# Expert rows added in DRAM by accumulating indirect DMAs

**Profiler page.** The page is one execution under the profiler, slowest core; times in us unless marked ns, Lnnn a source line. Parts: engine busy times, 40 slices in busy tenths (PEclk is TensorE's granted clock), DMA queues, the critical chain, the costliest instruction groups (busy, mean ns, idle before and its releaser), DMA issues.

```text
span 321.0 us, 6381 instructions
## 1 busy us (share of the span) xinstructions
PE 270.3 (84%) x1759; PEld 195.9 (61%) x1760; DVE 219.0 (68%) x668; ACT 158.4 (49%) x502; POOL 171.9 (54%) x212
## 2 busy tenths in 40 slices
PE   4799998879999895979698599999999999990830
PEld 4654486725565563656246388888888888860620
DVE  1587498969989899896189236666666666660680
ACT  2412188688887864863240145555555555520040
POOL 8500004686556437777778116666665655662780
PEclk9999999999999999999799789999999999995785
DMA  8999990000000000299995515544444444302951
GB/s 228 331 348 285 195 173 7 0 0 3 0 4 2 2 0 16 63 358 329 279 329 206 146 41 144 153 134 130 134 130 116 139 137 116 82 0 95 354 166 43
DMA packets 41767, 43.48 MB, mean 135 GB/s; under 512 B 5475, under 2 KB 39567, under 8 KB 41744
## 3 DMA queue, kind: packets, MB, share of 16 engines
q1 hardware_dynamic: 37184, 34.75, 40.2%
q0 software_dynamic: 4560, 8.44, 7.9%
HBM read 29.47 MB, written 17.76 MB: 147 GB/s over the span
## 4 chain that ended last, share of the span: by engine, by line
PE 55%; DVE 18%; POOL 10%; issue 6%; DMA 5%; ACT 2%; SPq 1%; POOLq 0%; DVEq 0%
PE bank L707 18%; PE bank L721 9%; POOL sorted_rows L1322 8%; PE bank L604 6%; PE bank L694 4%; PE bank L497 4%; PE bank L615 2%; PE bank L545 2%; PE bank L714 2%; PE bank L634 2%; DVE negmax L953 2%; DMA region_q<-in_ctx_dram 2%; DVE ssum L956 2%; DVE big L860 2%; DVE res L1084 1%
## 5 line engine op out<-in xcount | busy, mean ns | idle before, releaser
L1355 POOL DMA_INDIRECT routed_rows<-region_w,dest x63 | 62.0, 984 | 51.9 <-issue 33.5
L707 PE MATMUL bank<-big,region_q 128*128 x252 | 66.5, 388 | 0.4 <-ACT region_q L1224 0.4
L707 PEld LDWEIGHTS bank<-big,region_q 128*128 128x128 f32 x252 | 48.7, 194 | 7.4 <-issue 0.8
L1224 ACT ACTIVATE region_q<-bank,nw 128x128 f32<-128x128 f32 x126 | 39.3, 364 | 14.3 <-PE bank L694 14.1
L1046 DVE TENSOR_TENSOR region_q<-bank,region_q 128x128 f32<-128x128 f32 x63 | 18.4, 291 | 38.3 <-ACT region_q L1228 38.3
L1228 ACT ACTIVATE region_q<-bank 128x128 f32<-128x128 f32 x63 | 17.5, 277 | 50.3 <-PE bank L707 50.3
L721 PE MATMUL bank<-big,region_q 128*128 x126 | 37.8, 382 | 0.0
L1322 POOL DMA_INDIRECT sorted_rows<-region_v,row_i x32 | 32.8, 1026 | 8.7 <-issue 8.7
L604 PE MATMUL bank<-big,region_q 128*128 128x512 f32 x64 | 35.4, 640 | 2.5 <-ACT region_w L1198 1.3
L1335 POOL TENSOR_TENSOR region_w<-region_w,sinv 128x512 f32<-128x512 f32 x20 | 20.9, 1043 | 19.9 <-DVE sinv L967 19.8
L1056 DVE TENSOR_SCALAR region_w<-bank,region_q 128x256 f32<-128x256 f32 x63 | 30.1, 477 | 0.0
(11 more groups left out here) (207 smaller groups left out, 540.9 us busy)
## 6 DMA issues: line engine op xcount, KB each, us to landing
big<-in_L_ffn_w_dram SPq DMA_DIRECT2D x6, 1408.0 KB, 19.4
region_q<-sorted_rows SPq DMA_DIRECT2D x63, 129.0 KB, 2.1
sorted_rows<-fill SPq DMA_DIRECT2D x1, 4128.0 KB, 32.6
big<-routed_rows SPq DMA_DIRECT2D x8, 512.0 KB, 7.3
big<-in_L_ffn_w_dram SPq DMA_DIRECT2D x3, 1280.0 KB, 12.5
res<-in_x_dram SPq DMA_DIRECT2D x2, 512.0 KB, 4.7
out_dram<-res SPq DMA_DIRECT2D x8, 128.0 KB, 2.1
routed_rows<-region_w,dest POOLq DMA_INDIRECT x63, 2.3
```

The costliest lines, as they stand in the source:

```text
L707: ins = mm(bank[2 + i % 2][:, 0:GU], xe_T[i % 2][:, c, :], big[:, c * GU:][:, bass.ds(at, GU)], start=(c == 0), stop=(c == KC - 1))
L1224: ins = a.activation(xe_T[i % 2][:, c, :], bank[i % 2][:, c * P:(c + 1) * P], ACT.Copy, scale=nw[:, c:c + 1])
L1355: g.indirect_dma_start(routed_rows[:, :], bass.IndirectOffsetOnAxis(ap=dest[:, i:i + 1], axis=0), y_e[i], None, bounds_check=last_row, oob ...
```

**Starting point.**

- time, median of 3 runs: 324.6 us (324.3 to 325.17)
- span of the profiled execution: 321.0 us
- PE busy: 270.3 us (84%)
- VectorE busy: 219.0 us (68%)
- ScalarE busy: 158.4 us (49%)
- GpSimd busy: 171.9 us (54%)
- DMA traffic: 43.48 MB, mean 135 GB/s
- read back of `routed_rows`, 8 DMAs: 512.0 KB each

**Computes.**

```python
topk_w, topk_ids = lax.top_k(scores, K)              # K = 4 of E = 32 experts
topk_w = topk_w / jnp.sum(topk_w, axis=-1, keepdims=True)
ids = topk_ids.reshape(-1)
sort_idx = jnp.argsort(ids)
xs = jnp.take(flat, sort_idx // K, axis=0)
...
ys = lax.ragged_dot(silu(g) * u, w2, group_sizes)
y = jnp.zeros((T * K, H), ys.dtype).at[sort_idx].set(ys)
routed = jnp.sum(y.reshape(T, K, H) * topk_w[..., None], axis=1)
out = residual + (routed + shared).reshape(B, S, H)
x = _layernorm(x + out, axis=-1)
```

**Modification.**

`routed_rows` is replaced by two DRAM tensors of T + 128 rows. Both are filled with zeros early, behind the fill of `sorted_rows` on SyncE's queue. A row's number is that of its token; a row that belongs to no token goes to spare row T + p, so nothing is dropped. Even tiles of the loop are added to the first tensor and odd ones to the second by indirect DMAs that accumulate; a send waits until the send two before it has landed. The tail reads the two sums with 16 loads, TensorE adds them, and the additions of GpSimd and of VectorE at L1084 are gone.

```diff
-    routed_rows = nc.dram_tensor("routed_rows", [TOP * T, D], F32, kind="Internal").ap()
+    routed_sums = [nc.dram_tensor(f"routed_sum{a}", [T + P, D], F32, kind="Internal").ap() for a in range(SUMS)]
...
+            for a in range(SUMS):
+                load(routed_v[a], fill[:, 0:D].unsqueeze(1).to_broadcast([P, TT + 1, D]), zeroed)
...
             for t in range(TT):
-                load(y4[t], routed_v[:, t], ld_y[t])
+                for a in range(SUMS):
+                    load(y_sums[t][:, a, :], routed_v[a][:, t, :], ld_y[t])
...
-                for k in range(2):
-                    ins = mm(bank[t % 2][:, 0:D], ident[:, :], y4[t][:, k, :], start=(k == 0), stop=(k == 1))
+                for a in range(SUMS):
+                    ins = mm(bank[t % 2][:, 0:D], ident[:, :], y_sums[t][:, a, :], start=(a == 0), stop=(a == SUMS - 1))
...
-                v.tensor_tensor(dest[:, i:i + 1], rows_in[i][:, D:D + 1], skipped[:, j:j + 1] if isinstance(j, int) else
-                                skipped[:, bass.ds(j, 1)], ALU.add)
+                v.tensor_scalar(dest[:, i:i + 1], rows_in[i][:, D:D + 1], skipped[:, j:j + 1] if isinstance(j, int) else
+                                skipped[:, bass.ds(j, 1)], spare_row[:, 0:1], ALU.add, ALU.min)
...
-                if t < TT:
-                    dve.wait_ge(sum_read, t + 1)
-                    dve.wait_ge(late_sum_ready, t + 1)
-                    v.tensor_tensor(res[:, t, :], res[:, t, :], y4[t][:, 2, :], ALU.add).then_inc(y_used, 1)
...
-            def send_back(j, i):
+            pool.wait_ge(zeroed, 16 * SUMS)
+            def send_back(j, i, r):
+                if i >= SUMS:
+                    pool.wait_ge(row_out[i - SUMS], r * 16 + 16)
+                elif not isinstance(r, int) or r > 0:
+                    pool.wait_ge(row_out[i - SUMS + RING], r * 16)
                 pool.wait_ge(e_yw, j + 1)
                 pool.nop(nofuse=True)
-                g.indirect_dma_start(routed_rows[:, :], bass.IndirectOffsetOnAxis(ap=dest[:, i:i + 1], axis=0),
-                                     y_e[i], None, bounds_check=last_row, oob_is_err=False).then_inc(row_out[i], 16)
+                g.indirect_dma_start(routed_sums[i % SUMS][:, :], bass.IndirectOffsetOnAxis(ap=dest[:, i:i + 1], axis=0),
+                                     y_e[i], None, compute_op=ALU.add).then_inc(row_out[i], 16)
...
-            for t in range(TT + 2):
-                if t < TT:
-                    pool.wait_ge(ld_y[t], 16)
-                    g.tensor_tensor(y4[t][:, 2, :], y4[t][:, 2, :], y4[t][:, 3, :], ALU.add).then_inc(late_sum_ready, 1)
-                if t >= 2:
-                    inverse_std(0, final_mv, t - 1, at=t - 2).then_inc(final_rstd, 1)
+            for t in range(TT):
+                inverse_std(0, final_mv, t + 1, at=t).then_inc(final_rstd, 1)
```

More of the change, by code:

```diff
@@ L62, in decoder_layer @@
     RING = 8
+    SUMS = 2
     ROUNDS = NT // RING
@@ L74, in decoder_layer @@
     sorted_rows = nc.dram_tensor("sorted_rows", [E * T, ROW], F32, kind="Internal").ap()
-    routed_rows = nc.dram_tensor("routed_rows", [TOP * T, D], F32, kind="Internal").ap()
+    routed_sums = [nc.dram_tensor(f"routed_sum{a}", [T + P, D], F32, kind="Internal").ap() for a in range(SUMS)]
     first_rows = sorted_rows.rearrange("(e t) c -> t e c", e=E)[0:P]
-    routed_v = routed_rows.rearrange("(k t p) d -> p t k d", k=TOP, p=P)
+    routed_v = [a.rearrange("(t p) d -> p t d", p=P) for a in routed_sums]
     with ExitStack() as stack:
@@ L124, in decoder_layer @@
         act_T = [take(P) for _ in range(2)]
-        y4 = [big[:, t * TOP * D:(t + 1) * TOP * D].rearrange("p (k d) -> p k d", k=TOP) for t in range(TT)]
+        y_sums = [big[:, t * SUMS * D:(t + 1) * SUMS * D].rearrange("p (a d) -> p a d", a=SUMS) for t in range(TT)]
         region_w = sb("region_w", [P, 3072])
@@ L170, in decoder_layer @@
         tile_id = sb("tile_id", [P, 1])
+        spare_row = sb("spare_row", [P, 1])
         warm = sb("warm", [P, 1])
@@ L242, in decoder_layer @@
         ld_y = [sem(f"ld_y{t}") for t in range(TT)]
-        late_sum_ready = sem("late_sum_ready")
-        sum_ready, sum_read, y_used, final_stats = sem("sum_ready"), sem("sum_read"), sem("y_used"), sem("final_stats")
+        zeroed = sem("zeroed")
+        sum_ready, sum_read, final_stats = sem("sum_ready"), sem("sum_read"), sem("final_stats")
         final_mv, final_rstd, final_ready, stored = sem("final_mv"), sem("final_rstd"), sem("final_ready"), sem("stored")
@@ L776, in _ @@
             for t in range(TT):
-                pe.wait_ge(ld_y[t], 16)
+                pe.wait_ge(ld_y[t], 16 * SUMS)
                 if t >= 2:
                     pe.wait_ge(sum_read, t - 1)
-                for k in range(2):
-                    ins = mm(bank[t % 2][:, 0:D], ident[:, :], y4[t][:, k, :], start=(k == 0), stop=(k == 1))
+                for a in range(SUMS):
+                    ins = mm(bank[t % 2][:, 0:D], ident[:, :], y_sums[t][:, a, :], start=(a == 0), stop=(a == SUMS - 1))
                 ins.then_inc(sum_ready, 1)
@@ L1088, in _ @@
                 if t < TT:
-                    dve.wait_ge(y_used, t + 1)
+                    dve.wait_ge(sum_read, t + 1)
                     v.bn_stats(stats[:, t, :], res[:, t, :]).then_inc(final_stats, 1)
@@ L1274, in _ @@
             g.iota(tile_id[:, :], [[0, 1]], base=0, channel_multiplier=1, allow_small_or_imprecise_dtypes=True)
+            g.iota(spare_row[:, :], [[0, 1]], base=T, channel_multiplier=1, allow_small_or_imprecise_dtypes=True)
             link(g.affine_select(headmask[:, :], headmask[:, :], [[-HD, HG]], ALU.is_ge, 0.0, base=0, channel_multiplier=1))
@@ L1325, in number_rows @@
                 pool.wait_ge(bank_full, SEND_FREE[i])
-                g.iota(send[:, 2 * i:2 * i + 2, :, D], [[P, 2], [T, TOP]], base=2 * i * P, channel_multiplier=1,
+                g.iota(send[:, 2 * i:2 * i + 2, :, D], [[P, 2], [0, TOP]], base=2 * i * P, channel_multiplier=1,
                        allow_small_or_imprecise_dtypes=True).then_inc(dest_ready, 1)
@@ L1349, in _ @@
                 sort_rows(t)
-            last_row = pool.to_reg(TOP * T - 1)
-            def send_back(j, i):
+            pool.wait_ge(zeroed, 16 * SUMS)
[4 more added lines that the diff above has]
+                    pool.wait_ge(row_out[i - SUMS + RING], r * 16)
                 pool.wait_ge(e_yw, j + 1)
                 pool.nop(nofuse=True)
-                g.indirect_dma_start(routed_rows[:, :], bass.IndirectOffsetOnAxis(ap=dest[:, i:i + 1], axis=0),
-                                     y_e[i], None, bounds_check=last_row, oob_is_err=False).then_inc(row_out[i], 16)
-            with pool.Fori(0, ROUNDS) as r:
+                g.indirect_dma_start(routed_sums[i % SUMS][:, :], bass.IndirectOffsetOnAxis(ap=dest[:, i:i + 1], axis=0),
+                                     y_e[i], None, compute_op=ALU.add).then_inc(row_out[i], 16)
+            for i in range(RING):
+                send_back(i, i, 0)
+            with pool.Fori(1, ROUNDS) as r:
                 for i in range(RING):
-                    send_back(r * RING + i, i)
+                    send_back(r * RING + i, i, r)
             for i in range(REST):
-                send_back(ROUNDS * RING + i, i)
-            for t in range(TT + 2):
-                if t < TT:
-                    pool.wait_ge(ld_y[t], 16)
-                    g.tensor_tensor(y4[t][:, 2, :], y4[t][:, 2, :], y4[t][:, 3, :], ALU.add).then_inc(late_sum_ready, 1)
-                if t >= 2:
-                    inverse_std(0, final_mv, t - 1, at=t - 2).then_inc(final_rstd, 1)
+                send_back(ROUNDS * RING + i, i, ROUNDS)
+            for t in range(TT):
+                inverse_std(0, final_mv, t + 1, at=t).then_inc(final_rstd, 1)
 _INS = ['x', 'ctx_1024', 'fside_BxSx2_0', 'L0_attn_Wq', 'L0_attn_Wk', 'L0_attn_Wv', 'L0_attn_Wo', 'L0_xattn_Wq', 'L0_xattn_Wkv',
```

**Effect.** Slower: a run takes 11.5% more time than it did.

The kernel after takes 361.2 us (median of 4 runs, 360.98 to 363.29), the kernel before 324.45 us (322.16 to 325.17): a ratio of 1.115 (95% interval 1.110 to 1.121), so 37 us slower. The forecast was 331 us, and no more than 350 us.

A forecast was written before the change was run, and what follows sets the result against it. TensorE was taken to pace the expert loop and VectorE the tail, with the new wait slowing the loop. 324.6 us, less 4 (tail), plus 9.5 (loop), plus 1 (last landing), gave about 331 us, range 320 to 350 us.

The forecast's parts named there:

- TensorE sets the pace before, and the new wait can displace it: Expert loop: TensorE paces sends at one per 1.61 us; the added wait leaves only 0.8 us spare per two tiles.
- Two tiles take a landing plus about 0.2 us of waking: Expert loop: two tiles may not take less than one landing plus about 0.2 us; 3.2 us are available.
- The landing grows from 2.4 to 3.4 us: Expert loop: a send's time from issue to landing rises from 2.4 us median to an estimated 3.4 us.
- Extra rows: Expert loop: 128 rows per tile instead of about 65 real ones, 4 more packets per engine, 0.36 us per landing.
- The second read of 8 rows per engine: Expert loop: accumulating also reads 8 packets per engine, about 0.36 us per landing, plus 0.3 us latency.
- The pace becomes 1.77 us, 9.5 us in all: Expert loop: estimated time per tile 1.77 us, up from 1.61 us, adding about 9.5 us over 61 tiles.
- The instruction stays as it is: Expert loop: GpSimd's time per send was given as 0.98 us, with no growth priced in.
- the forecast's rival: Landing stays under 3.1 us, loop keeps 1.61 us, only the tail counts: about 321.5 us; chance of faster 0.32.
- The tail gives back 4 us: Tail behind the loop: dropping the L1084 addition and shortening the first read back save about 4 us together.
- the 1.35 us of the forecast: Tail: expected time per tile without the L1084 addition, down from 1.70 us, as the waits beside it partly stay.
- The last landing grows by 1 us, and the zero fill is free: Loop's end: last landing, 2.10 us before, grows by 1 us; zero fill falls into early idle DMA queue time.
- The price of the range's far end: Slow case: an accumulate costing twice the estimate would give over 345 us; the range ended at 350 us.

**Why the prediction was wrong.**

The cause of the slowdown: each accumulating send has to wait until the send two before it has landed. One link of that chain is a landing (mean 3.84 us) and a wake-up, the time from the landing to the start of GpSimd's next send (mean 0.84 us). That is 4.68 us, where TensorE needs 3.25 us for two tiles. The sends start one per 2.34 us instead of 1.61 us, which is 45 us over 62 intervals. The experiments show it from both sides. With one sum, so that each send waits for its predecessor, a send starts per 4.65 us and the kernel took 506.2 us. With four sums, so that it waits for the one four before, it is 1.86 us and 342.6 us. With plain sends under the same waits it is 1.70 us and 323.25 us, and with the wait alone put into the kernel before, 1.64 us and 328.0 us. So about 30 us of the loop's 45 us need the long landing and the tight wait together. The other 15 us come from GpSimd's longer instruction, 1.55 us in place of 0.98 us. Accumulating without any wait was not run.

- **TensorE sets the pace before, and the new wait can displace it.** Right. It was the right place to look, and the direction, slower, followed from it.
- **Two tiles take a landing plus about 0.2 us of waking.** This is the step that failed: the form was right, and both terms of the sum were too small. No row stood behind the 0.2 us. The wake-up is 0.84 us in the mean, 0.64 us more, half of which, 0.32 us, falls on each tile: 20 us over the loop. The trace of the kernel before already had it. Its timeline:

```profile
237.03 0.48 DVE L1056 TENSOR_SCALAR region_w<-bank,region_q 128x256 f32<-128x256 f32 x1
...
238.27 0.98 POOL L1355 DMA_INDIRECT routed_rows<-region_w,dest  x1 [0.64 <-issue]
```

  VectorE is done at 237.51 and the send that needs it starts at 238.27, 0.76 us later. The gap of 0.30 us between two sends whose waits have long been met is another quantity. The page puts the first gap down to "issue", and it looks free as long as TensorE sets the pace.
- **The landing grows from 2.4 to 3.4 us.** Its mean became 3.84 us, 0.44 us above the forecast, or 14 us over the loop. (The 2.4 us of before also covered the reads back; the sends alone took 2.3 us.) Its make-up was wrong too. Extra rows were charged 0.36 us, but plain sends of the same 128 rows land in 2.4 us. The second read of 8 rows per engine was charged 0.36 us as well, though 8 packets at the forecast's own 89 ns are 0.71 us, and no row stood behind the 0.3 us of latency. Two things grow with the accumulation. GpSimd's instruction goes from 0.96 to 1.55 us, which the forecast had at nothing. The engines' work per send goes from 0.36 to 1.13 us: about one packet for every row instead of a few larger ones. The two increases, 0.59 and 0.77 us, add up to 1.36 us, about what the landing grew; that it is their sum is read off, not isolated by a run. By the fit in the Trainium skill, page "DMA: Bandwidth & Descriptors", section "Anatomy of one DMA — SWDGE (gpsimd) path" (a fixed 2.0 us plus the bytes at 436 GB/s), 128 KB are an estimated 2.3 us; the plain sends agree with 2.4 us, the accumulating ones, at 3.8 us, don't.
- **The pace becomes 1.77 us, 9.5 us in all.** It became 2.34 us and 45 us. The forecast's own terms give (3.4 + 0.2) / 2 = 1.80 us, not 1.77 us; with the measured means the same formula gives (3.84 + 0.84) / 2 = 2.34 us. So the missing 36 us are 20 us of wake-up, 14 us of landing and 2 us of that sum.
- **The instruction stays as it is.** It was silently taken at 0.98 us. At 1.55 us, plus the 0.30 us between sends, GpSimd can't go below 1.85 us, so even with a chain that doesn't bind the loop would have lost 15 us, as the kernel with four sums showed (1.86 us). This alone decided against the forecast's rival, in which the loop keeps its pace and the whole takes 321.5 us. The Trainium skill, page "Perfetto Trace Analysis", section "DMA Instruction — SWDGE (GPSIMD)", says that such an instruction ends in the profile when its descriptors are written and not when the data have moved; the trace agrees, with 1.55 us for the instruction against 3.8 us to the landing.
- **The tail gives back 4 us.** The size was right, 4.7 us, from 20.8 to 16.1 us, and so was the first read: it takes 2.7 us from its issue to TensorE's start (339.77 to 342.43). The step from tile to tile was not the 1.35 us of the forecast. TensorE stands still for over 20 us ahead of the tail, and while it forms the first three sums its clock is granted at about half (0.52 from 342.4 to 347.8 us, the level of 1.2 GHz for nearly all of it), so these come 1.6 us apart. The last five steps (347.84 to 352.53 us) take 0.94 us each at full clock. The two misses partly cancel, so the size owes something to luck.
- **The last landing grows by 1 us, and the zero fill is free.** The landing grew by 1.55 us. The fill is free: the first send starts at 190.7 us, against 191.0 us.
- **The end of the span stays as it is.** The forecast left it out. GpSimd's drain, the instruction that ends the span, takes 8.47 us before and 4.98 us after, so 3.5 us come back.
- **The price of the range's far end.** An accumulate at twice the estimate was put at over 345 us, and the upper bound at 350 us. By the forecast's own formula a landing that grows by 2 us instead of 1 us gives (4.4 + 0.2) / 2 = 2.3 us per tile and about 365 us. Of the growth only the first 0.6 us are free (3.2 us less 2.4 us and 0.2 us), so twice the growth costs far more than twice the time.

**What to carry to other kernels.**

When a change turns independent transfers into a chain, price one link from the trace: the landing, and the time from a met wait to the start of the next instruction. The latter is hidden in gaps that the page calls "issue" as long as another engine is slower. Divide by the number of chains and compare with the pace of the loop; more chains help only down to what the issuing instruction takes by itself, here 1.86 us with four. Set the bounds by the same formula, as beyond its spare time a chain costs in every tile. A tail of a few microseconds is poor pay for a cost in every one of 63 tiles: 4.7 us came back for 45 us spent.

The wait between accumulating DMAs to the same rows can't simply be left out: the Trainium skill, page "DMA: Bandwidth & Descriptors", section "Rules for kernel authors", says that nothing holds the bytes between an accumulate's read and its write, and that one has to wait for the earlier DMA's semaphore. No run here shows it.

**What the runs showed of the hardware that was not expected.**

- An accumulating indirect DMA of 128 rows of 1 KB keeps GpSimd 1.55 us, a plain one of the same rows 0.96 us.
- It makes about 141 packets of 128 ns per send, where the plain one makes 47 of 122 ns with a mean of 2.7 KB.
- Its landing takes 3.8 us (median) with two chains and with one, and 4.6 us with four, when the DMA engines are 80 to 90% busy.
- From a landing to the start of the indirect DMA of GpSimd that waits for it, it takes at least 0.76 us in the kernel after where the sends are written out one by one, and at least 0.81 us where they stand in the loop instruction. If the waits have long been met, the gap to the instruction before is 0.30 us.
- GpSimd's drain at the end of the program takes 8.46 to 8.47 us in the three kernels with plain sends (before, the wait alone, plain sends under the new waits) and 4.98 us in the three with accumulating ones (one, two and four sums). Every other engine is done by then, so the span is 3.5 us shorter with accumulating sends. Taking the accumulation out of the kernel after is enough to bring the long drain back; why is open.
